# First constants, table loads, output products, an early weight split and the router logits moved in a fused decoder layer

## The chip, the cores and the metric

The kernel runs as one launch on the 8 cores of one Trainium2 chip, with one batch element on each core. The cores exchange nothing. The metric is the device time of the slowest core, in microseconds (us), as the median of several runs.

## The reference, cut to what matters

Every core computes one decoder layer for 224 tokens of 512 channels, 16 heads of 32, with 750 context tokens. Three sublayers follow each other, each behind a layer norm and added to x.

```python
def reference(x, ctx, ...):
    x = x + attn(_layernorm(x), Wq, Wkv_short, Wkv_long, Wo, mix_weight, decay_factor)
    x = x + xattn(_layernorm(x), ctx, Wq, Wkv, Wo)      # rotary q and k, 750 keys
    x = x + ffn(_layernorm(x), router_w, ...)           # 4 experts, each an attention
    return x
# attn: alpha * softmax(q k_short / sqrt(32) + decay_bias) v_short
#       + (1 - alpha) * softmax(q k_long / sqrt(32)) v_long, then @ Wo
# ffn:  probs = softmax(x @ router_w + router_b); a token belongs to its two best experts;
#       out += probs[e] * (attention among the members of e with wq, wk, wv, wo and biases)
```

## The kernel before

The kernel has two blocks of code. The first, `attentions`, holds self attention (names that begin with `a`) and cross attention (`x`). The second, `experts` (`e`), holds the router and the four experts. Between them all engines meet at a barrier. In each block every engine has a program of its own in a fixed order, and semaphores tie them together; there is no scheduler. TensorE is PE, VectorE DVE, ScalarE ACT, GpSimd POOL; SP only issues DMAs.

Precision is kept by splitting. An fp32 operand becomes a high part, rounded to fp32r, and a low part, which is the operand minus the high part. A product is then three fp32r products (high high, high low, low high). ACT rounds the high part; DVE (first block) or POOL (`e_w_low`, L1253, second block) subtracts.

Products of a projection go through two PSUM banks, `bank0` and `bank1`, in a fixed order of jobs (`BankRing`). A job takes its bank when the job two places before it has been read; the reader says so with `ring.freed`.

**Start.** DVE normalises the two halves of the tokens (`dve_norm_rows`, L278 to L287), PE transposes them, and ACT copies them out as `xnt`. The jobs are then `a.q0`, `a.q1` (plain fp32), `a.ks0`, `a.ks1`, `a.kl0`, `a.kl1` (keys of the short and the long attention) and four value jobs, from split operands. DVE works a small chain of constants for the decay bias (L826 to L840, from the scalars `knobs` and the table `dist`), then the low part of `xnt` (L854), then the low parts of the weights (L849), each behind a job as `split_behind` says:

```python
split_behind = {None: "ks", "a.q0": "kl", "a.ks1": "vs", "a.kl1": "vl"}
```

The low part of a job (`a_q_low` and so on, L860) frees its bank. ACT needs the constants (`bias_ready`) only to scale `a.ks0` and `a.ks1`, PE only for the first scores.

**Tables.** The rotary tables `cos` and `sin` lie over what the weight halves of self attention used, so SP loads them behind the last value job. In SP's queue they stand behind the 24 copies that build the stacks (`load_stack`). PE needs them at the job `x.rk0`, which stands beside the scores of self attention.

**Cross attention.** A stretch of 24 tiles (4 groups `r` of 6 tiles) ends it: PE scores (L1083), ACT exp (L785), PE value products (L207). For the denominators POOL adds tiles in pairs (L705) and PE sums a pair (L1101). The exps and the pair sums lie in the space of `x_k_raw` and `x_k_high`, and the trace shows them by these names. DVE inverts and divides each group (L911, L916, L944), and the last group goes by halves. `pe_output` then multiplies by the output weight, `x.out0` and `x.out1`, four products each, one for each group `r`; DVE adds the result to x and normalises again, one half of the tokens after the other (`dve_residual`), and PE transposes into `st` (L1126).

**Experts.** Sixteen weights (`WEIGHT_ORDER`) of 128x2048 come through five raw slots of `c.w`. Four are loaded during cross attention (`load_expert_weight`). In the second block ACT rounds each (L1264) and POOL subtracts (L1253). ACT also copies `st` twice, as fp32 `raw` for the router logits and as the high part of `xnt`; DVE makes the low part (L1333). PE's program is: logits, then `0.q0`, `0.q1`, `0.k0`, `0.k1` (24 products each), the mask (L1563), `0.v0`, `0.v1`, and the scores of expert 0 (L1485). DVE works out mask and gate from the logits. ACT's program is: round weight (0,0), copy `raw`, round `xnt`, round (0,1), exp of the router, round (0,2), then read `0.q0`.

## Time and profile before

| what | us |
|---|---|
| runs: median, lowest, highest | 426.42, 423.33, 440.2 |
| the profiled execution: its own time | 423.47 |
| its span, slowest core (5) of 412.1 to 421.7 | 421.7 |
| busy of the span, PE, PEld | 369.6, 262.9 |
| busy of the span, DVE, ACT, POOL | 225.6, 144.3, 128.1 |

The span of a core runs from its first to its last instruction, and 1.77 us of the execution's time lie outside it. PEld is TensorE loading weights, which goes on beside the products. "Granted clock" is the share of TensorE's full speed that it was given. In a timeline row the bracket holds the idle time of the engine just before, and what ended it.

### The profile page before, as it was taken

Reading aid. Unit: us, or ns where it says so; the run is one execution under the profiler, and the core shown is the slowest. Engines: PE = TensorE matmul, PEld = TensorE weight load, DVE = VectorE, ACT = ScalarE, POOL = GpSimd, SP = SyncE. Lnnn points to the kernel's source line nnn. Section 1 sums busy time; section 2 is a strip of 40 time slices with the busy share of each in tenths; the row PEclk is TensorE's granted clock in tenths of the full one; section 3 lists DMA queues with packets and bytes.
Section 4 is the critical chain, followed back from the end, with each engine's and each line's share of the span. In section 5 each row is a group of like instructions: output and inputs, shape, how many; then the busy total and the mean of one; then the engine's idle time right before and its main releaser. Section 6 shows DMA issues by size and latency. Waiting matters only on the chain. (4 is left out here: it accounts for less than half of the span.)

```text
span 421.7 us, 7406 instructions; the slowest of 8 cores (412.1 to 421.7 us)
## 1 busy us (share of the span) xinstructions
PE 369.6 (88%) x3206; PEld 262.9 (62%) x3206; DVE 225.6 (54%) x344; ACT 144.3 (34%) x160; POOL 128.1 (30%) x74
## 2 busy tenths in 40 slices
PE   1799999999989898889876999999999999496756
PEld 1797766666438455555525989768867886264424
DVE  4563469167653495462366235286558654844451
ACT  1633200435331104334608473643263126003400
POOL 3005015343002003333507889534364004000300
PEclk9999999999999899687995999999999999876858
DMA  7988795000596502024007966524400000000001
GB/s 217 343 291 200 179 286 173 3 2 2 102 213 129 131 2 100 2 101 164 40 0 198 299 238 227 129 88 101 101 2 2 2 2 2 2 0 2 2 0 44
DMA packets 10864, 43.39 MB, mean 103 GB/s; under 512 B 2704, under 2 KB 3184, under 8 KB 7280
## 3 DMA queue, kind: packets, MB, share of 16 engines
q1 hardware_dynamic: 10448, 41.54, 34.6%
q0 software_dynamic: 384, 1.38, 1.5%
q8 instruction: 25, 0.41, 0.4%
q14 instruction: 7, 0.06, 0.0%
HBM read 32.22 MB, written 0.46 MB: 77 GB/s over the span
## 5 line engine op out<-in xcount | busy, mean ns | idle before, releaser
L1253 POOL TENSOR_TENSOR e_w_low<-w,e_w_high 128x2048 fp32r<-128x2048 f32 x16 | 73.5, 4604 | 97.3 <-ACT e_w_high L1264 97.3
L138 PE MATMUL bank<-e_xnt,e_w_high 128*128 128x224 f32 x256 | 46.2, 285 | 0.7 <-POOL e_w_low L1253 0.7
L1284 ACT ACTIVATE e_p<-st,e_mask 112x1792 f32<-112x1792 f32 x16 | 28.1, 1756 | 50.5 <-PE st L1523 50.5
L138 PEld LDWEIGHTS bank<-e_xnt,e_w_high 128*128 128x128 f32 x256 | 40.6, 199 | 2.4 <-issue 2.2
L1376 DVE TENSOR_REDUCE e_neg_max<-st 112x8 f32<-112x1792 f32 x16 | 32.4, 2022 | 16.5 <-PE st L1489 16.4
L1415 DVE RECIPROCAL e_recip<-pv 128x224 f32<-128x224 f32 x16 | 24.9, 1557 | 28.1 <-PE pv L1545 27.8
L924 DVE TENSOR_REDUCE neg_max<-st 112x1 f32<-112x752 f32 x32 | 29.1, 938 | 20.0 <-PE st L1051 20.0
L138 PE MATMUL bank<-e_xnt,e_w_low 128*128 128x224 f32 x128 | 35.9, 281 | 0.0
L1264 ACT CAST e_w_high<-w 128x2048 fp32r<-128x2048 f32 x16 | 30.3, 1899 | 7.4 <-PE bank L138 4.9
L138 PE MATMUL bank<-e_w_high,e_o_split 128*112 128x512 f32 x64 | 23.6, 434 | 4.5 <-issue 4.5
L1051 PE MATMUL st<-x_k_stack,q_stack 96*112 96x376 f32 x64 | 21.4, 431 | 4.7 <-DVE neg_max L924 4.2
L138 PEld LDWEIGHTS bank<-e_xnt,e_w_low 128*128 128x128 f32 x128 | 25.4, 199 | 0.0
L1485 PE MATMUL st<-e_k,e_q 32*112 32x224 f32 x256 | 19.0, 385 | 7.1 <-DVE e_neg_max L1376 7.1
L1519 PE MATMUL st<-e_q,e_k 32*112 32x224 f32 x256 | 20.3, 406 | 4.9 <-ACT e_p L1284 2.7
L705 POOL TENSOR_TENSOR x_k_high<-x_k_raw 125x896 f32<-125x896 f32 x6 | 12.5, 2090 | 37.5 <-ACT x_k_raw L785 37.5
L982 PE MATMUL bank<-w,x_ctx 128*125 128x512 f32 x48 | 23.7, 621 | 0.0
L978 PE MATMUL bank<-x_ctx,w 128*128 128x375 f32 x64 | 23.4, 480 | 0.0
L785 ACT ACTIVATE x_k_raw<-st 125x896 f32<-125x896 f32 x18 | 16.5, 917 | 19.3 <-PE st L1083 19.3
L1545 PE MATMUL pv<-e_p,e_v 112*32 112x224 f32 x256 | 20.3, 393 | 2.7 <-DVE e_o_split L1419 2.7
L138 PE MATMUL bank<-e_w_high,e_xnt 128*112 128x512 f32 x64 | 21.6, 402 | 0.0
L1051 PEld LDWEIGHTS st<-x_k_stack,q_stack 96*112 96x112 f32 x64 | 10.6, 198 | 16.7 <-DVE neg_max L924 12.2
L1545 PE MATMUL pv<-e_p,ones 112*32 112x224 f32 x256 | 20.1, 388 | 0.0
(191 smaller groups left out, 741.4 us busy)
## 6 DMA issues: line engine op xcount, KB each, us to landing
w<-in_e_w_q SPq DMA_DIRECT2D x4, 1024.0 KB, 6.5
w<-in_e_w_k SPq DMA_DIRECT2D x4, 1024.0 KB, 5.7
w<-in_e_w_v SPq DMA_DIRECT2D x4, 1024.0 KB, 5.2
w<-in_e_w_out SPq DMA_DIRECT2D x16, 256.0 KB, 5.6
x_k_stack<-x_k_high SPq DMA_DIRECT2D x8, 375.0 KB, 6.7
x_ctx<-in_ctx_t SPq DMA_DIRECT2D x1, 1500.0 KB, 23.4
x_k_stack<-x_k_raw SPq DMA_DIRECT2D x4, 375.0 KB, 6.5
w<-in_a_w_q SPq DMA_DIRECT2D x1, 1024.0 KB, 8.3
```

The lines of the kernel that those rows point to most:

```text
L138: mm = pe.matmul(o, a, b, start=(i == 0), stop=(i == len(products) - 1))
L924: dve.tensor_reduce(c.neg_max[:, 0, q, M * r + m:M * r + m + 1], c.st[job_slot(i)][0:T, :, 0:CHUNK], AX.XY, ALU.max, negate=True).then_inc ...
L978: mm = pe.matmul(bank[:, 0:HALF], x_w["k"][:, k, m * 128:(m + 1) * 128], ctx_sb[:, k, part], start=(k == 0), stop=last)
L982: mm = pe.matmul(bank[0:CK, :], ctx_sb[:, k, j * CK:(j + 1) * CK], x_w["v"][:, k, :], start=(k == 0), stop=last)
L1051: mm = pe.matmul(c.st[job_slot(k)][0:T, h, 0:CHUNK], q_stack[0:SPLIT_ROWS, r, m, q * T:(q + 1) * T], k_stack[0:SPLIT_ROWS, r, m, h * (C - ...
L1253: pool.tensor_tensor(w_low[:, i], c.w[:, RAW_SLOTS[j % RAWS], :, :], w_high[:, i].bitcast(F32), ALU.subtract).then_inc(w_ready, 1)
L1264: act.copy(w_high[:, i], c.w[:, RAW_SLOTS[j % RAWS], :, :]).then_inc(w_rounded, 1)
L1284: act.activation(p_sb[0:T, n % slots].rearrange("p r a n -> p r (a n)"), c.st_all[0:T, :, 0:2 * L], ACT.Exp, bias=mask[:, e, i % QT:i % QT ...
L1376: dve.tensor_reduce(neg_max[:, q, :, 2 * pair:2 * pair + 2], c.st_all[0:T, :, 0:2 * L].rearrange("p r (a n) -> p r a n", a=2), AX.X, ALU.m ...
L1415: chain.link(dve.reciprocal(recip[:], bank[:, L:2 * L]))
L1519: pe.matmul(c.st_all[0:T, r, a * L:(a + 1) * L], qk["k"][rows_of(r), e % 2, m, t * T:(t + 1) * T], qk["q"][rows_of(r), e % 2, m, :], start ...
L1545: mm = pe.matmul(c.pv[m % NPV][rows_of(r), sums * L:(sums + 1) * L], left, p_sb[0:T, n % slots, r, a, :], start=(t == 0 and not sums), sto ...
```

## The change

It touches five places.

1. The chain of constants on DVE becomes `prepare_bias()` and runs behind the job `a.q1`; the split of the weight `kl` moves behind `a.q1` too, on ACT and on DVE.
2. Tensors are laid out anew, so that the tables lie over the halves of `vs` alone, and SP waits for `a.vs1` instead of the last value job.
3. `x.out0` and `x.out1` take the products of the groups 0 to 2 first and wait for the last division only ahead of the fourth.
4. The first expert weight, (0,0), is split in the first block: ACT rounds it in four pieces behind the exps of the tiles 12, 13, 14 and 16, DVE subtracts two pieces each at the tiles 18 and 19. POOL begins with (0,1), and SP no longer waits for the split of (0,0) before it loads into that slot.
5. In the second block ACT rounds `xnt` first, one bank of `st` after the other, DVE makes the low part bank by bank, ACT copies `raw` after that, and PE works `0.q0` ahead of the logits.

```diff
-        split_behind = {None: "ks", "a.q0": "kl", "a.ks1": "vs", "a.kl1": "vl"}
+        split_behind = {None: "ks", "a.q1": "kl", "a.ks1": "vs", "a.kl1": "vl"}
...
+        first_weight_at = [R // 2 * group_tiles + i for i in (0, 1, 2, 4)]
...
-                wait_done(sp, ring, values_a[-1])
+                wait_done(sp, ring, "a.vs1")
...
+                    if i in first_weight_at:
+                        k = first_weight_at.index(i)
+                        act.wait_ge(c.raw_loaded[0], raw_landed(0))
+                        act.copy(c.w_first[0][:, k, :], w[:, RAW_SLOTS[0], k, :]).then_inc(c.first_high, 1)
...
+                    if job == "a.q1":
+                        prepare_bias()
                     split_behind_job(job)
...
+                    if what == "tile" and i - (R - 1) * group_tiles in range(0, 2):
+                        for k in range(2 * (i % 2), 2 * (i % 2) + 2):
+                            dve.wait_ge(c.first_high, k + 1)
+                            dve.tensor_tensor(c.w_first[1][:, k, :], w[:, RAW_SLOTS[0], k, :],
+                                              c.w_first[0][:, k, :].bitcast(F32), ALU.subtract).then_inc(c.first_split, 1)
...
-                    pe.wait_ge(last_divided, q + 1)
-                    pe_output(pe, ring, f"x.out{q}", q, [x_w["out"]], [o_sb])
+                    job = f"x.out{q}"
+                    take_bank(pe, ring, job)
+                    for r in range(R):
+                        if r == R - 1:
+                            pe.wait_ge(last_divided, q + 1)
+                        mm = pe.matmul(ring.bank(job)[0:T, :], o_sb[:, r, q * T:(q + 1) * T], x_w["out"][:, r, :],
+                                       start=(r == 0), stop=(r == R - 1))
+                    mm.then_inc(ring.ready, 1)
...
-                    if j >= RAWS:
-                        sp.wait_ge(w_ready, j - RAWS + 1)
+                    if j > RAWS:
+                        sp.wait_ge(w_ready, j - RAWS)
...
-                for j, (e, i) in enumerate(WEIGHT_ORDER):
-                    pool.wait_ge(w_rounded, j + 1)
+                for j, (e, i) in list(enumerate(WEIGHT_ORDER))[1:]:
+                    pool.wait_ge(w_rounded, j)
...
-                round_weight(0, 0)
-
-                st = c.st[0][:, :, 0:2 * L]
-                act.copy(halves_of_banks(raw[:]), st).then_inc(raw_ready, 1)
-                act.copy(halves_of_banks(xnt[:, 0, :, :]), st).then_inc(split_high, 1)
+                for b in range(2):
+                    act.copy(halves_of_banks(xnt[:, 0, :, :])[:, b, :], c.st[0][:, b, 0:2 * L]).then_inc(split_high, 1)
+                for b in range(2):
+                    act.wait_ge(split, b + 1)
+                    act.copy(halves_of_banks(raw[:])[:, b, :], c.st[0][:, b, 0:2 * L]).then_inc(raw_ready, 1)
...
+                pe.wait_ge(split_high, 2)
+                take_bank(pe, ring, "0.q0")
+                for m in range(2):
+                    products = [(half[:, k, m * 128:(m + 1) * 128], xnt_parts[0][:, k, :]) for k in range(KC) for half in w[0]]
+                    products += [(w[0][0][:, k, m * 128:(m + 1) * 128], xnt_parts[1][:, k, :]) for k in range(KC)]
+                    for i, (left, right) in enumerate(products):
+                        if i == 2 * KC:
+                            pe.wait_ge(split, 2)
...
-                pe.wait_ge(split, 1)
-                for job in early:
+                for job in early[1:]:
                     do(f"0.{job}")
```

On DVE, at the start of self attention, this stands before (`a_exp_scale`, `a_distances` and `a_diagonal` end the chain of constants, `a_w_low` is the low part of a weight):

```order
L838 CAST a_distances<-a_dist 112x448
L840 TENSOR_SCALAR a_diagonal<-ident,a_slope_high 112x112
L854 TENSOR_TENSOR a_xnt_low<-xnt_rot,a_xnt_high 128x896
L849 TENSOR_TENSOR a_w_low<-w,a_w_high 128x2048
L860 SCALAR_TENSOR_TENSOR a_q_low<-bank,a_q_high 128x448
L849 TENSOR_TENSOR a_w_low<-w,a_w_high 128x2048
L860 SCALAR_TENSOR_TENSOR a_q_low<-bank,a_q_high 128x448
L860 SCALAR_TENSOR_TENSOR a_ks_low<-bank,a_key_scale,a_ks_high 128x448 x2
```

and this now:

```order
L287 TENSOR_SCALAR xn<-x_sb,mean_var,rstd 112x512
L868 TENSOR_TENSOR a_xnt_low<-xnt_rot,a_xnt_high 128x896
L863 TENSOR_TENSOR a_w_low<-w,a_w_high 128x2048
L874 SCALAR_TENSOR_TENSOR a_q_low<-bank,a_q_high 128x448 x2
L840 TENSOR_SCALAR a_slope<-a_knobs 128x1
L841 TENSOR_SCALAR a_slope<-a_slope 128x1
L842 CAST a_slope_high<-a_slope 128x1
L843 TENSOR_SCALAR a_is_flat<-a_slope 128x1
```

The low parts of `xnt` and of the weight `ks` come ahead of the constants, and so do both low parts of q; the 13 instructions of the constants follow, and only then the split of `kl` and the low parts of `ks`.

On PE, at the end of cross attention (`o` is the divided result, `w` the output weight; in brackets what an instruction waits for), before:

```order
L207 MATMUL pv<-x_k_high,ones 32x224 x4
L138 MATMUL bank<-w,o 112x512 [waits x_last_divided,ax_bank_free0,x_pv_free,x_w_loaded_out]
L138 MATMUL bank<-w,o 112x512 x3
L138 MATMUL bank<-w,o 112x512 [waits ax_bank_free1,x_last_divided]
L138 MATMUL bank<-w,o 112x512 x3
L1126 MATMUL st<-ident,xn 128x112 [waits last_normed]
L1126 MATMUL st<-ident,xn 128x112 x3
```

and now:

```order
L207 MATMUL pv<-x_k_high,ones 32x224 x4
L1147 MATMUL bank<-w,o 112x512 [waits ax_bank_free0,x_pv_free,x_w_loaded_out]
L1147 MATMUL bank<-w,o 112x512 x2
L1147 MATMUL bank<-w,o 112x512 [waits x_last_divided]
L1147 MATMUL bank<-w,o 112x512 [waits ax_bank_free1]
L1147 MATMUL bank<-w,o 112x512 x2
L1147 MATMUL bank<-w,o 112x512 [waits x_last_divided]
L1153 MATMUL st<-ident,xn 128x112 [waits last_normed]
L1153 MATMUL st<-ident,xn 128x112 x3
```

Three of the four products of a half need only the groups that were divided earlier; the wait for `x_last_divided` has moved to the fourth.

On PE, at the start of the experts (`e_raw` feeds the logits), before:

```order
L1448 UNCONDITIONAL_BRANCH [waits barrier_Pool_Activation_PE_DVE_SP_release]
L138 MATMUL pv<-router_w,e_raw 112x4 [waits e_raw_ready,router_loaded]
L138 MATMUL pv<-router_w,e_raw 112x4 x7
L138 MATMUL bank<-e_xnt,e_w_high 128x224 [waits e_w_ready,e_split]
L138 MATMUL bank<-e_xnt,e_w_high 128x224
L138 MATMUL bank<-e_xnt,e_w_low 128x224
```

and now, from the last products of `0.q0` on (the first of the 24 waits for `e_split_high` alone):

```order
L1590 MATMUL bank<-e_xnt,w_first_low 128x224
L1590 MATMUL bank<-e_xnt,w_first_high 128x224 [waits e_split]
L1590 MATMUL bank<-e_xnt,w_first_high 128x224 x3
L138 MATMUL pv<-router_w,e_raw 112x4 [waits e_raw_ready,router_loaded]
L138 MATMUL pv<-router_w,e_raw 112x4 x7
L138 MATMUL bank<-e_xnt,w_first_high 128x224 x2
L138 MATMUL bank<-e_xnt,w_first_low 128x224
```

The logits have moved behind `0.q0`, and neither `0.q0` nor `0.q1` waits for `e_w_ready`, the semaphore of POOL's splits.

## Rows read from the trace of the kernel before

**Rows 1.** Spans and mean granted TensorE clock of two cores.
```profile
core 3: 412.6 us, clock 0.950
...
core 5: 421.7 us, clock 0.927
```

**Rows 2.** The chain that ended last, core 5: start us, us, what.
```profile
222.57 1.91 ACT e_w_high L1264
224.55 4.53 POOL e_w_low L1253
...
229.22 12.95 PE bank L138 x96
```

**Rows 3.** Timeline, core 5: start us, us, engine, line, op, tiles [idle before <-releaser].
```profile
11.37 8.07 PE L138 MATMUL bank<-xnt_rot,w 128*128 128x224 f32 x32 [0.68 <-ACT xnt_rot L258]
...
14.94 0.15 DVE L826 TENSOR_SCALAR a_slope<-a_knobs 128x1 f32<-128x1 f32 x1 [5.32 <-DMA a_knobs<-in_decay]
...
17.29 1.08 DVE L854 TENSOR_TENSOR a_xnt_low<-xnt_rot,a_xnt_high 128x896 fp32r<-128x896 f32 x1
...
18.29 2.29 DVE L849 TENSOR_TENSOR a_w_low<-w,a_w_high 128x2048 fp32r<-128x2048 f32 x1
19.57 0.54 ACT L724 ACTIVATE a_q_high<-bank 128x448 fp32r<-128x448 f32 x1
20.50 0.62 DVE L860 SCALAR_TENSOR_TENSOR a_q_low<-bank,a_q_high 128x448 fp32r<-128x448 f32 x1
21.03 2.28 DVE L849 TENSOR_TENSOR a_w_low<-w,a_w_high 128x2048 fp32r<-128x2048 f32 x1
...
21.26 0.34 PE L138 MATMUL bank<-a_xnt_high,a_w_high 128*128 128x224 f32 x1 [1.82 <-DVE a_q_low L860]
```

**Rows 4.** Timeline of TensorE's first scores, SP's table load, and TensorE's wait.
```profile
43.55 0.27 PE L184 MATMUL st<-a_k_stack,q_stack 96*112 96x224 f32 x1
...
51.05 0.45 SPq L604 DMA_DIRECT2D x_sin<-in_sin  x1
...
56.62 0.87 PE L972 MATMUL bank<-x_k_raw,x_rot 128*128 128x375 f32 x2 [0.66 <-issue]
```

**Rows 5.** Timeline of the end of cross attention.
```profile
199.35 0.92 ACT L785 ACTIVATE x_k_raw<-st 125x896 f32<-125x896 f32 x1 [0.60 <-PE st L1083]
...
205.67 2.09 POOL L705 TENSOR_TENSOR x_k_high<-x_k_raw 125x896 f32<-125x896 f32 x1 [0.56 <-ACT x_k_raw L785]
...
208.01 0.56 PE L1101 MATMUL pv<-x_k_high,ones 125*32 125x224 f32 x8
...
208.76 0.56 PE L207 MATMUL pv<-x_k_high,ones 125*32 125x224 f32 x8
...
210.81 7.09 PE L138 MATMUL bank<-w,o 128*112 128x512 f32 x16 [1.49 <-DVE o L944]
```

**Rows 6.** Timeline of the start of the experts.
```profile
225.42 3.12 PE L138 MATMUL pv<-router_w,e_raw 128*112 128x4 f32 x16 [3.12 <-ACT e_raw L1290]
...
227.12 2.04 DVE L1336 CAST e_ones_row<-e_one 112x128 fp32r<-112x128 f32 x1
...
229.91 1.88 ACT L1264 CAST e_w_high<-w 128x2048 fp32r<-128x2048 f32 x1
...
234.22 0.79 ACT L1272 ACTIVATE e_q<-bank,e_bq 128x224 f32<-128x224 f32 x2 [2.44 <-PE bank L138]
...
248.06 0.65 PE L1485 MATMUL st<-e_k,e_q 32*112 32x224 f32 x8
```

**Rows 7.** Page, the span in 40 slices of 10.5 us: granted TensorE clock.
```profile
PEclk9999999999999899687995999999999999876858
```

**Rows 8.** Windows, core 5: PE, PEld, DVE, ACT, POOL busy (count), clock, DMA, GB/s.
```profile
229.20:233.20 4.00, 3.98 (x19) 4.00 (x20) 3.41 (x30) 2.00 (x2) 4.00 (x1) 0.50 1.01 324
233.20:242.00 8.80, 8.80 (x79) 8.80 (x79) 1.61 (x6) 4.15 (x7) 7.45 (x3) 0.99 1.06 290
```

**Rows 9.** The same windows' columns, core 3.
```profile
221.90:227.70 5.80, 5.74 (x27) 5.77 (x28) 5.05 (x36) 2.23 (x4) 5.80 (x2) 0.50 1.00 356
```

More of the change, by code:

```diff
@@ L416, in __init__ @@
         self.rstd = sb("rstd", [T, QT])
+        self.first_high, self.first_split = (ctx.enter_context(nc.semaphore(f"first_{what}"))
+                                             for what in ("high", "split"))
         self.xn = sb("xn", [T, QT, D])
@@ L428, in __init__ @@
         self.raw_loaded = [ctx.enter_context(nc.semaphore(f"raw_loaded{i}")) for i in range(RAWS)]
+        with ExitStack() as first_scope:
+            self.w_first = [first_scope.enter_context(nc.sbuf_tensor(f"w_first_{half}", [128, KC, D], F32R))
+                            for half in ("high", "low")]
 def attentions(nc, c, x_in, a_weights, mix, decay, dist_in, ident_in, ctx_in, x_weights, cos_in, sin_in, rot_in,
@@ L1189, in experts @@
         chained = new_sem("dve_chain")
-        w_high, w_low = (sb(f"w_{half}", [128, 4, KC, D], F32R) for half in ("high", "low"))
+        sb("first_room", [128, 2, KC, D], F32R)
+        w_high, w_low = ([first[:]] + [sb(f"w_{half}{i}", [128, KC, D], F32R)[:] for i in range(1, 4)]
+                         for half, first in zip(("high", "low"), c.w_first))
         xnt = sb("xnt", [128, 2, KC, L], F32R)
@@ L1449, in _ @@
             def _(pe):
-                w = [[half[:, i, :, :] for half in (w_high, w_low)] for i in range(4)]
+                w = [[half[i] for half in (w_high, w_low)] for i in range(4)]
                 xnt_parts = [xnt[:, half, :, :] for half in range(2)]
@@ L1454, in wait_weight @@
                 def wait_weight(e, i):
-                    pe.wait_ge(w_ready, WEIGHT_ORDER.index((e, i)) + 1)
+                    if (e, i) != (0, 0):
+                        pe.wait_ge(w_ready, WEIGHT_ORDER.index((e, i)))
                 def do(job):
```

63 lines of the change are left out of this document (35 added, 28 removed).

## The prediction

> **What bounds the kernel now.** I read the spans of all cores first. The execution took 423.47 us, and the slowest core, 5, spans 421.7 of them; core 3 spans 412.6 at a granted clock of 0.950 against 0.927 [rows 1]. The cores run the same program, so 9.1 us between them are clock, not work. From the page's busy shares the reader sees PE at 88% and every other engine at 54% or less: PE is the bound on the average, and a change gains only where PE waits or runs at the lower level. So the second view is the chain that ended last, around the seam of the two blocks. It goes through ACT and POOL, a rounding of 1.91 us and a subtraction of 4.53 us, before PE may start the 96 products of the first expert [rows 2]. The third view is the timeline, at three places where PE is idle ahead of a product that the change touches: 1.82 us at 21.26 [rows 3], 0.66 at 56.62 [rows 4], 1.49 at 210.81 [rows 5]. The fourth is the windows, for the pace of a product at either clock level [rows 8, 9].
>
> **Part 1, constants behind `a.q1`.** PE ends the products of q at 11.37 + 8.07 = 19.44 and goes on at 21.26, when DVE has freed the bank of `a.q0` [rows 3]. DVE was late because the constants held it from 14.94 to 17.29, 2.35 us, ahead of the low part of `xnt` [rows 3]. Without them the low part of ks ends at about 20.58 - 2.35 = 18.2 and the low part of `a.q0` by 19.0, so PE starts ks at 19.6, 1.66 us earlier. That is the upper bound, and most of it is given back: the constants now stand ahead of the split of kl. ACT ends the high part of `a.q1` at 19.57 + 0.54 = 20.11 [rows 3]; DVE takes 0.53 for the low part (start to start, 20.50 to 21.03), 2.35 for the constants and 2.2 for the split (18.29 to 20.50), which is 25.2, then 0.62 for the low part of `a.ks0`, whose bank `a.kl0` takes. `a.kl0` starts at about 26.0. Before, it started after 48 products of 8.80/79 = 0.111 us [rows 8], at 21.26 + 5.35 = 26.6. The gain is 0.6. After that DVE's steps hang on PE's again, and PE has no gap. Queued behind the constants on DVE are just that split and the ks parts; ACT's wait for `bias_ready` ends by about 22.6, when `a.ks0` is done at about 22.3, and costs PE nothing beyond that. Bounds: 0.3 and 1.66; I take 0.6.
>
> **Part 2, table loads.** PE waits 0.66 us for them at `x.rk0` [rows 4]. But the wait that is relaxed had ended long before: the scores behind the last value job begin at 43.55, and the load of `sin` is issued at 51.05 [rows 4], because the stack copies stand ahead in SP's queue. I cost the relaxed wait at nothing. The stack copies may start up to 1.7 us earlier with part 1, but they share the transfers' pace, and PE comes 0.6 earlier too. Bounds: 0.6 lost, 0.66 gained; I take 0.
>
> **Part 3, output products.** The last value product begins at 208.76 and ends at 209.32; the output products begin at 210.81 [rows 5]. Eight products in 7.09 us are 0.89 each, so the three that no longer wait fill 209.4 to 212.0, and the division has ended by 210.8. PE is 1.4 us earlier, and DVE's residual and norm behind it are bound by this start. Bounds 1.2 and 1.49; I take 1.4.
>
> **Part 4, first weight split in cross attention.** ACT gets four roundings of 128x512. The trace has none; a quarter of the 1.91 us of 128x2048 is 0.48 [rows 2] and an exp of 896 columns is 0.92 [rows 5]. I take 0.6. The gap ahead of an exp of the tile stretch is 0.60 at 199.35 [rows 5], so ACT is late by some tenths at most, and catches up, since it waits for PE at every tile. DVE gets four subtractions, a quarter of 2.29 each plus something, 0.7 us [rows 3], in a stretch where it is idle. What they can hurt is POOL. The rounding of 128 columns at 227.12 took DVE 2.04 us [rows 6], until 229.16, while POOL subtracted until 229.08 [rows 2]: they do hold each other up. POOL's last pair begins at 205.67, takes 2.09, and PE uses it at 208.01 [rows 5]. That leaves 0.25 us. If each subtraction waits for a pair and then holds the next, the fourth lands at 205.7, POOL's last pair ends at 208.5, and PE loses 0.5. Bounds 0 and 0.7; I take 0.2 lost.
>
> The Trainium skill, page "SBUF — State Buffer", says of the port pair that VectorE and GpSimd share that it is an exclusive lock which the loser waits for until the other's instruction ends, also for a VectorE operation with two inputs in SBUF against a GpSimd one that reads it. By that rule the loss would be the full 0.5 us, and the sum would be 0.3 less; the row at 227.12 bears the rule out for a rounding.
>
> **Part 5, the start of the experts.** I count from the release of the barrier, 222.57 [rows 2]. Before, the scores of expert 0 begin at 248.06 [rows 6], 25.5 us later. Now ACT rounds two banks of `xnt`, 0.5 each by half of the exp of 0.92 [rows 5], and `0.q0` starts at 1.1. In between lie no weight and no POOL. But the granted clock is 0.50 here, and 19 products take 4.00 us, 0.21 each, against 0.111 at 0.99 [rows 8]. Core 5 got its clock back 4.0 us after its first expert product, core 3 only after 5.8 [rows 8, 9]. With 4.9 in between, `0.q0` ends at 6.1. The logits took 3.12 at the lower level [rows 6]; at the full one they take between half of that and all of it, 2.4. They end at L = 8.5. (4.0 and 1.56 give 7.3; the lower level throughout gives 9.3.)
>
> The next wait is `0.k0`, which takes the bank of `0.q0`. ACT reads that bank only after the rounding of (0,2), which stands behind the router's exp. From the end of the logits at 228.54 to the end of that rounding at 231.79 [rows 6] it took 3.25, of which 0.6 was DVE's held-up rounding (until 229.16), now over in time; so 2.7, plus 0.79 to read the bank and 0.1. `0.k0` starts at L + 3.6, and 0.9 us of idle PE appear behind `0.q1`. The weight (0,1) is ready at 4.1 + 4.6 = 8.7 and does not bind. (The biases that the reading waits for had landed by 234.22 [rows 6], 11.7 on this count at the latest.) Then two jobs, 48 x 0.111 = 5.35, and mask and values as before, from 242.17 [rows 2] to 248.06, 5.9. The scores begin at L + 14.85 = 23.35, and the gain is 25.5 - 23.35 = 2.1. Bounds by L alone: 1.3 and 3.3. The mask needs some 30 small instructions on DVE, each like the 0.15 at 14.94 [rows 3] with a pause behind it, about 6 us from the logits, and PE takes it at L + 9.0; (0,2) is ready at L + 7.3, PE needs it at L + 9.3. SP's earlier load of (1,2) stands behind the biases in the same queue. From here on PE goes through as before, so the gain stays.
>
> **Sum.** 0.6 + 0 + 1.4 - 0.2 + 2.1 = 3.9 us, and 423.47 - 3.9 = 419.6. The profiled execution lies 2.95 below the median of the runs shown, 426.42, and beside the lowest, 423.33. With all terms at their ends, the gain is 1.5 to 7.1.
>
> **The rivals.**
>
> *The lower clock lasts (B).* `0.q0` is followed by logits that stream four columns a product. Before, 3.12 us of logits did not raise the clock; it rose only 4.0 to 5.8 us into the dense products [rows 6, 8, 9]. If `0.q0`'s 5.1 us do not raise it either and the logits break what it began, `0.q1` runs at 0.21 too: L = 9.3, `0.q1` ends at 13.9 to 14.4, the clock is back 13.3 to 15.1 after the barrier, `0.k1` ends between 19.3 and 20.2, and the scores begin at 25.2 to 26.1. Part 5 is then worth between 0.3 gained and 0.6 lost. At 0.3 lost the sum is 1.5, and the time 422.0. For it: the clock stands at 0.50 through the logits. Against it: `0.q0` alone is longer than the 4.0 of core 5.
>
> The Trainium skill, "TensorE: Matmul & The Clock Gate", Part 1, says that the lower level is the default and that sustained activity releases it. By it both cases are possible, and B is where the logits break the activity.
>
> *No core loses its clock in cross attention (C).* The page's row of slices has 6, 8 and 7 between 168 and 200 us on core 5 [rows 7]; core 3 kept its clock and spans 9.1 less [rows 1]. If the new timing spares all eight cores, the slowest looks like core 3: 412.6 + 1.77 - 3.9 = 410.5. Against it: the change moves nothing but 0.6 us ahead of that stretch, and it needs eight cores at once.
>
> *The tile stretch loses its clock (D), the slower side.* Place: the tiles 12 to 23, from 189 to 209. If the roundings on ACT or the held-up pairs on POOL make PE wait in tile after tile, PE may fall to the lower level and stay there through the rest of the stretch. It decides from the point where ACT is late by more than its 0.60 gap or POOL by more than 0.25. The price is one such loss as between core 5 and core 3, at most 9.1: 419.6 + 9.1 = 428.7, 1.2% above before. Against it: the waits reckoned above are 0.5 us in all.
>
> *The edits only move waits (E).* Part 1 gives back all, part 3 stays, the bank of `0.q0` comes late: 1.0 us of gain, 422.5.
>
> **How the numbers follow.** Forecast 0.52, B 0.24, E 0.07, C 0.07, D 0.07, other 0.03. The forecast's own range is 423.47 less 1.5 to 7.1, 416.4 to 422.0. The range given must also hold B and E and the 3 us by which the runs shown differ, so it goes to 426.5; downwards it goes to 412.5, between forecast and C. A measurement of this kernel tells 2% from no change, some 8.5 us. Only C passes that downwards, with a little of the rest: 0.09. D alone does not reach it upwards; 0.04 for D with a second loss. Within 2%: 0.87.
>
> **What would show each step.** Right: PE starts `a.ks0` within 0.3 of the end of q, and a gap of about 1 us stands ahead of `a.kl0` instead; the products of `x.out0` follow the last value product at once; the first expert product comes 1.1 us after the barrier; the bank of `0.q0` makes PE wait about 1 us ahead of `0.k0`; from the barrier to the scores it is about 23.4 us. Wrong: POOL's last pair later than PE's use of it by more than 0.5; a granted clock of 0.5 beyond the logits (B), or between the tiles 12 and 23 on more cores than before (D); the wait at `x.rk0` gone or over 1 us; or a gain of the seam that is lost again at a weight of a later expert.

## The result and the profile after

The changed kernel took 419.51 us, median of 21 runs (417.23 to 423.83), against 424.04 (419.81 to 440.2, 21 runs) for the kernel before. The ratio is 0.9945, 95% interval 0.9919 to 0.9972: 2.3 us less, 1.2 to 3.4. (The two medians differ by 4.5 us, since they hold slow runs, in which one half of the chip has a lower clock than the other, and the kernel before had more of them; the ratio leaves these out.) The forecast was 3.9 us less, within 2% of before. That the time came out so near to the 419.6 forecast is in part luck: the gain was 2.3 and not 3.9, and the parts that make it up are not the ones that I had reckoned.

The profiled execution took 418.44 us. The spans of all cores, as in [rows 1]:

```profile
core 0: 408.5 us, clock 0.967
...
core 2: 416.6 us, clock 0.938
core 3: 411.5 us, clock 0.941
```

Core 2 is now the slowest, core 3 a typical one, and core 0 the one that lost least clock. To see where time went, I took the same stations on all eight cores of both traces, and the mean over the cores of each stretch between two of them. The end is here the issue of the last store; a core's span goes on for 2.4 us behind it.

| stretch, mean of 8 cores | before | after | difference |
|---|---|---|---|
| first product of q to first of ks | 9.92 | 8.42 | -1.50 |
| to the first scores of self attention | 22.98 | 23.34 | +0.36 |
| to the first scores of cross attention | 99.10 | 98.76 | -0.34 |
| to the first output product of cross attention | 64.55 | 61.32 | -3.23 |
| to the first transpose of the new norm | 7.36 | 7.39 | +0.03 |
| to the barrier | 4.68 | 4.38 | -0.30 |
| barrier to the first scores of expert 0 | 26.05 | 25.46 | -0.59 |
| to the end | 168.75 | 170.52 | +1.77 |

Two lines of it contradict the forecast: the experts' start gained 0.6, not 2.1, and the tail (from the first scores of expert 0 on) lost 1.8. The lines add up to 3.8 us less, while the runs gave 2.3: a pair of executions holds what the clock happened to do in each of them too.

**The start.** The timeline of core 2, for [rows 3]; the columns are start, duration, engine, line, operation, tiles, and the idle time before with what ended it:

```profile
20.15 0.42 PE L138 MATMUL bank<-a_xnt_high,a_w_high 128*128 128x224 f32 x1
...
23.97 2.28 DVE L863 TENSOR_TENSOR a_w_low<-w,a_w_high 128x2048 fp32r<-128x2048 f32 x1
...
26.17 1.27 DVE L874 SCALAR_TENSOR_TENSOR a_ks_low<-bank,a_key_scale,a_ks_high 128x448 fp32r<-128x448 f32 x2
...
26.99 0.34 PE L138 MATMUL bank<-a_xnt_high,a_w_high 128*128 128x224 f32 x1 [1.17 <-DVE a_ks_low L874]
```

PE starts ks at once behind q, and a gap of 1.17 us stands ahead of `a.kl0` instead, as reckoned (about 1).

**Cross attention.** Core 3, where [rows 5] had no such work: ACT's last rounding, DVE's subtractions and POOL's pairs.

```profile
187.45 0.62 ACT L798 CAST w_first_high<-w 128x512 fp32r<-128x512 f32 x1
189.02 8.21 DVE L959 TENSOR_TENSOR w_first_low<-w,w_first_high 128x512 fp32r<-128x512 f32 x4
189.08 2.58 POOL L713 TENSOR_TENSOR x_k_high<-x_k_raw,x_k_high 125x896 f32<-125x896 f32 x1 [0.66 <-ACT x_k_high L793]
191.74 2.43 POOL L713 TENSOR_TENSOR x_k_high<-x_k_raw 125x896 f32<-125x896 f32 x1
194.40 2.28 POOL L713 TENSOR_TENSOR x_k_high<-x_k_raw,x_k_high 125x896 f32<-125x896 f32 x1 [0.23 <-ACT x_k_high L793]
197.06 2.13 POOL L713 TENSOR_TENSOR x_k_high<-x_k_raw 125x896 f32<-125x896 f32 x1 [0.38 <-ACT x_k_raw L793]
```

Four subtractions take 8.21 us together. POOL's pairs grow from 2.1 to 2.58 us, and each later pair starts closer behind its exp, so the delay is used up: the last pair takes 2.13 again, and PE does not wait for it. The shortest stretch from the first scores of cross attention to the output products is 59.64 us here and 59.64 without part 4 (e7).

The output products (part 3), core 3:

```profile
198.75 0.39 DVE L932 TENSOR_TENSOR o<-recip,pv 128x224 f32<-128x224 f32 x1
200.16 0.56 PE L207 MATMUL pv<-x_k_high,ones 125*32 125x224 f32 x8
200.65 1.11 PE L1147 MATMUL bank<-w,o 128*112 128x512 f32 x2
```

They follow the last value products at once; the wait of 1.49 us is gone on all eight cores.

**The start of the experts.** Core 3, for [rows 6], with the barrier at 212.42:

```profile
213.44 0.56 PE L1590 MATMUL bank<-e_xnt,w_first_high 128*128 128x224 f32 x1 [1.29 <-ACT e_xnt L1317]
...
218.71 0.40 PE L138 MATMUL pv<-router_w,e_raw 128*112 128x4 f32 x2
...
222.55 0.21 ACT L1323 ACTIVATE e_probs<-e_shifted 112x8 f32<-112x8 f32 x1 [4.74 <-DVE e_shifted L1379]
222.66 1.88 ACT L1293 CAST e_w_high<-w 128x2048 fp32r<-128x2048 f32 x1
224.45 0.78 ACT L1301 ACTIVATE e_q<-bank,e_bq 128x224 f32<-128x224 f32 x2
```

and the windows of PE on the same core (length, busy with count, granted clock, share of the DMA engines, GB/s), for `0.q0`, the logits, `0.q1` and what follows, as in [rows 8, 9]:

```profile
213.40:218.70 5.30, 5.26 (x24) 0.50 0.81 244
218.70:221.50 2.80, 2.80 (x17) 0.50 0.99 290
221.50:226.50 5.00, 5.00 (x25) 0.50 1.02 392
226.50:232.00 5.50, 5.50 (x51) 0.99 0.99 210
```

The clock is at the lower of its two levels (1.2 GHz) through `0.q0`, the logits and `0.q1`, and comes back 14.2 us after the barrier (14.0 to 14.2 on six cores). The scores begin at 238.15, 25.7 after it. Six cores show 25.6 to 25.8, core 1 26.4. Core 0 got its clock back inside `0.q0`:

```profile
214.10:217.30 3.20, 3.17 (x15) 0.50 0.79 227
217.30:218.50 1.20, 1.20 (x12) 0.94 0.99 273
218.50:220.00 1.50, 1.50 (x19) 1.00 1.03 279
```

There the scores begin 23.21 us after the barrier, where the forecast had 23.35.

**The tail.** Windows of the last expert on a core of before (4), on core 3 of after, and on core 5 of before:

```profile
377.00:385.00 8.00, 6.67 (x82) 0.57 0.01 2
385.00:394.00 9.00, 6.12 (x124) 1.00 0.01 2
394.00:405.00 11.00, 6.57 (x46) 0.53 0.00 0
```

```profile
373.00:384.00 11.00, 9.27 (x106) 0.53 0.01 1
384.00:390.00 6.00, 4.26 (x84) 1.00 0.01 3
390.00:404.00 14.00, 8.40 (x57) 0.52 0.00 0
```

```profile
383.00:394.00 11.00, 9.25 (x98) 0.53 0.01 1
394.00:400.00 6.00, 4.34 (x88) 1.00 0.01 3
400.00:414.00 14.00, 8.32 (x57) 0.52 0.00 0
```

The work is the same; the two stretches at the lower level are 3 us longer each on core 3 of after than on core 4 of before. Core 5 of before has the long ones too, so the change alone does not make them.

### The profile page after: what moved, and what is told of

Same layout as the page of the kernel before. It is cut to its first block and busy times, and to the rows that moved or that the text cites. A ratio compares the mean times of both kernels' runs of the same rounds, so it can differ in the third digit from the quotient of the medians.

```text
span 416.6 us, 7412 instructions; the slowest of 8 cores (408.5 to 416.6 us)
## 1 busy us (share of the span) xinstructions
PE 366.7 (88%) x3206; PEld 263.2 (63%) x3206; DVE 231.8 (56%) x349; ACT 144.7 (35%) x165; POOL 124.7 (30%) x73
## 5 line engine op out<-in xcount | busy, mean ns | idle before, releaser
L1282 POOL TENSOR_TENSOR e_w_low<-w,e_w_high 128x2048 fp32r<-128x2048 f32 x12 | 55.2, 4607 | 95.6 <-ACT e_w_high L1293 95.6
L999 PE MATMUL bank<-x_ctx,w 128*128 128x375 f32 x64 | 24.7, 502 | 0.0
L1293 ACT CAST e_w_high<-w 128x2048 fp32r<-128x2048 f32 x12 | 22.7, 1898 | 4.8 <-PE bank L138 4.8
L1072 PE MATMUL st<-x_k_stack,q_stack 96*112 96x376 f32 x64 | 19.5, 394 | 5.3 <-DVE neg_max L940 4.7
L294 DVE TENSOR_REDUCE neg_max<-st 112x4 f32<-112x896 f32 x16 | 17.2, 1088 | 10.0 <-PE st L166 8.9
L1003 PE MATMUL bank<-w,x_ctx 128*125 128x512 f32 x48 | 22.5, 595 | 0.0
L138 PE MATMUL bank<-e_xnt,e_w_high 128*128 128x224 f32 x128 | 22.1, 277 | 0.0
L138 PE MATMUL bank<-e_xnt,w_first_high 128*128 128x224 f32 x112 | 21.7, 298 | 0.0
L793 ACT ACTIVATE x_k_raw<-st 125x896 f32<-125x896 f32 x18 | 16.5, 918 | 13.5 <-PE st L1104 13.3
L690 POOL TENSOR_TENSOR x_k_raw<-x_k_raw,x_cos 128x375 f32<-128x375 f32 x8 | 7.3, 913 | 45.0 <-PE bank L993 45.0
L138 PEld LDWEIGHTS bank<-e_xnt,e_w_high 128*128 128x128 f32 x128 | 19.6, 192 | 0.8 <-issue 0.6
```

Of the source, the lines that this page charges most:

```text
L138: mm = pe.matmul(o, a, b, start=(i == 0), stop=(i == len(products) - 1))
L999: mm = pe.matmul(bank[:, 0:HALF], x_w["k"][:, k, m * 128:(m + 1) * 128], ctx_sb[:, k, part], start=(k == 0), stop=last)
L1003: mm = pe.matmul(bank[0:CK, :], ctx_sb[:, k, j * CK:(j + 1) * CK], x_w["v"][:, k, :], start=(k == 0), stop=last)
L1282: pool.tensor_tensor(w_low[i], c.w[:, RAW_SLOTS[j % RAWS], :, :], w_high[i].bitcast(F32), ALU.subtract).then_inc(w_ready, 1)
L1293: act.copy(w_high[i], c.w[:, RAW_SLOTS[j % RAWS], :, :]).then_inc(w_rounded, 1)
```

## The experiments

All are timed against the kernel before on their own chip. A ratio is set by the slowest of eight cores, so beside it stands the mean span of all cores over the timed runs that the ratio counts. It was 415.4 to 415.5 us for the kernel before with e1 to e11, and 419.0 with e12, on a later call.

| run | ratio (95%) | mean span |
|---|---|---|
| e5 changed kernel again | 0.9923 (0.9878 to 0.9968) | 413.2 |
| e1 part 1 undone | 1.0058 (1.0017 to 1.0098) | 415.4 |
| e2 part 3 undone | 1.0034 (0.9996 to 1.0073) | 414.5 |
| e7 parts 1 to 3 alone | 0.9928 (0.9888 to 0.9968) | 413.7 |
| e6 eight subtractions | 1.0028 (0.9995 to 1.0061) | 417.9 |
| e3 logits first | 0.9937 (0.9900 to 0.9975) | 411.4 |
| e4 both q jobs first | 0.9844 (0.9774 to 0.9914) | 409.2 |
| e8 products in the seam's gaps | 0.9957 (0.9922 to 0.9992) | 414.0 |
| e9 = e4 and e8 | 0.9785 (0.9715 to 0.9855) | 407.0 |
| e10 = e9, and in the tail's gaps | 0.9623 (0.9574 to 0.9671) | 400.6 |
| e11 = e9, tables earlier | 0.9829 (0.9787 to 0.9871) | 407.7 |
| e12 = e10, part 1 undone | 0.9630 (0.9579 to 0.9681) | 403.9 |

The intervals overlap for many pairs; the traces decide more than the ratios do. The scatter of the runs gives a mean span a standard error of some 0.3 us, 0.5 for e4 and e11, so a difference of two of them is clear from about 0.9 us on. e4 and e9 rest on three runs each.

**e5, the changed kernel as a measure for the others.**

> The changed kernel itself, as the measure for the other three runs beside it. Ratio to the kernel before 0.992 to 0.997. Its profiled execution again shows on most cores 25.7 us from the barrier to the first scores of the experts and on one or two 23.2, by when the granted clock comes back.

Its mean span is 2.3 us below before. In its trace (423.67 us, one of its longer executions) five cores show 25.7 us from the barrier to the scores, and three 23.2, 23.5 and 24.1, one more than expected: how long the clock stays down differs from execution to execution.

It goes by where the clock falls. The five traces with this start of the experts (after, e1, e2, e5, e6) have 40 cores. On 19 the clock fell 0.37 to 0.78 us after the barrier; there it came back 14.0 to 14.4 after it, and the scores began at 25.6 to 25.9. On the other 21 it fell ahead of the barrier or 0.79 to 0.96 after it, and came back inside `0.q0` or just behind it, 4.2 to 6.7 after the barrier. The scores then began at 22.6 to 24.3, and on four cores, where it fell a second time in the wait ahead of `0.k0`, at 25.5 to 27.4.

**e1, part 1 undone.**

```diff
-        split_behind = {None: "ks", "a.q1": "kl", "a.ks1": "vs", "a.kl1": "vl"}
+        split_behind = {None: "ks", "a.q0": "kl", "a.ks1": "vs", "a.kl1": "vl"}
...
+                prepare_bias()
                 dve.wait_ge(xnt_rounded, 1)
...
-                    if job == "a.q1":
-                        prepare_bias()
                     split_behind_job(job)
```

> The changed kernel with the constants ahead of the low part of xnt again, and the split of kl behind a.q0 again. Theory 1 (the part is worth the 0.6 us reckoned): the ks products start 1.4 us later, the gap of 1.2 us ahead of the first kl product is gone, the scores of self attention begin 0.6 later, and the time is 0.6 us above the changed kernel's. Theory 2 (PE then waits for the rotation tables at x.rk0, whose landing does not follow PE): the scores begin 0.6 later, x.rk0 not; the time is the same within 0.2. Theory 3: the constants' delay on DVE costs more than reckoned, over 1.2 us.

Against the trace of after, the ks products start 1.4 us later behind the first product of q, the gap ahead of kl is gone, and the scores begin 0.4 later; against that of e5 they begin 0.7 later (medians). The mean span is 2.2 us longer. Theory 1 fits the trace up to the scores, theory 3 the spans.

**e12, the same in a kernel whose clock stays up later on.** Its base is e10, below.

> The kernel of e10, whose granted clock stays up from the seam to the end, with part 1 undone (constants ahead of the low part of xnt, split of kl behind a.q0). What is still open is whether part 1 is worth the 0.6 to 1.0 us that the traces show up to the first scores, or the 2.2 us by which the mean span of e1's cores lies above the changed kernel's. Theory 1 (0.6 to 1.0, the rest was clock in other stretches): ratio to before 0.964 to 0.966, mean span of the cores 1 us above e10's 400.6. Theory 3 (2 us or more, through waits that follow from the later start): mean span 402.5 or more, and the trace shows where between the first scores and cross attention PE comes later.

The ratio does not tell it from e10 (0.9630 against 0.9623). Its mean span is 3.3 us above e10's, but the kernel before was 3.5 us longer beside it too: against that, e12 gains 15.1 us and e10 14.9. The two ran on different chips, and the trace of e12 holds what no other trace here does: on six cores the granted clock stood at 0.81 for 2 to 15 us at a time, as on core 4 from about the first scores of expert 0 on:

```profile
236.00:251.00 15.00, 15.00 (x148) 13.42 (x148) 7.06 (x5) 7.07 (x7) 13.79 (x4) 0.81 0.97 325
```

So e12 does not size part 1, and it stays open between theory 1 and 3; that it is worth nothing in this setting is not ruled out either. The trace shows a mechanism that I had left out. Core 2 of e12, first its timeline, then a window:

```profile
22.87 0.52 PE L138 MATMUL bank<-a_xnt_high,a_w_high 128*128 128x224 f32 x1 [3.76 <-DVE a_q_low L875]
```

```profile
21.00:28.00 7.00, 5.13 (x24) 5.17 (x25) 4.45 (x4) 1.73 (x2) 0.00 (x0) 0.52 0.97 322
```

With the constants in front PE waits 1.0 to 3.8 us ahead of ks. On the four cores where it waits 2.0 or more, its clock then falls to 0.5, on the others not. It fell on three of eight in the trace of before, with waits of 1.8 to 2.3, and on one of eight in e1, with 1.9, though another core of e1 waited 2.2 and kept its clock. With part 1 it fell there on no core of the eleven traces that I have.

**e2, part 3 undone.**

```diff
-                    job = f"x.out{q}"
-                    take_bank(pe, ring, job)
...
+                    pe.wait_ge(last_divided, q + 1)
+                    pe_output(pe, ring, f"x.out{q}", q, [x_w["out"]], [o_sb])
```

> The changed kernel, each output product of cross attention waiting ahead for the division of its rows again. Theory 1: from the last value product to the barrier it is 1.4 to 1.5 us longer, and the time 1.4 above the changed kernel's. Theory 2 (a shorter idle stretch ahead of the output products keeps PE's clock or loses it elsewhere): the same place costs 1.4 us, but the time moves by less than 0.7 or by more than 2.5.

The wait of 1.49 us is back, and the shortest stretch from the first scores of cross attention to the output products grows from 59.64 to 61.20. From the first transposes to the barrier it is 0.3 to 0.4 longer on the seven cores where the clock falls ahead of the barrier. But the clock that falls earlier also comes back earlier: on five of these the scores begin 22.6 to 23.3 us after the barrier (on the other two it falls a second time). The mean span is 1.3 us longer, which is theory 1; the traced execution, with 413.4, is no longer than that of the changed kernel, 413.2.

**e7, parts 1 to 3 alone**, the kernel before with those hunks of the change.

> The kernel before with the parts 1, 2 and 3 alone: no weight split in cross attention, the start of the experts as before. Theory 1 (the recorded sizes: parts 4 and 5 are worth 1.9 us): ratio to before 0.995 to 0.996, 1.9 us above the changed kernel. Theory B (parts 4 and 5 are worth 0.3 where the clock stays at 0.50 through the logits and 0.q1, 2.9 where not): 0.3 to 1.0 us above the changed kernel; from the barrier to the scores 26.1.

0.5 us above the changed kernel in mean span, which is within the error, and 25.5 from barrier to scores against 25.7 (medians). The 1.9 of theory 1 is ruled out, and B's price for parts 4 and 5 together fits; its 26.1 from barrier to scores did not come. On seven cores the clock falls 0.5 to 1.0 after the barrier, where it fell ahead of it on six cores of before (26.1 to 26.3). Where the clock falls 0.4 to 0.8 us after the barrier, the parts 4 and 5 thus buy nothing: 25.4 to 25.6 without them, 25.6 to 25.9 with them.

**e6, twice the subtractions.**

```diff
                             dve.wait_ge(c.first_high, k + 1)
+                            chain.link(dve.tensor_tensor(xnt_rot[:, 0:D], w[:, RAW_SLOTS[0], k, :],
+                                                         c.w_first[0][:, k, :].bitcast(F32), ALU.subtract))
```

> The changed kernel with each of DVE's four subtractions of the first weight in cross attention preceded by a copy of itself that writes to a dead tile: eight instead of four. Theory 1 (DVE and POOL hold each other off the port one instruction at a time): each added one takes 2.1 to 2.6 us where a pair runs, delays the pairs by 0.6 each, 2.4 in all; POOL has 0.57 of slack a pair, so its last pair ends up to 1.5 us late, PE waits 0.3 to 1.5 us in the tiles 20 to 23, and the time rises by that. Theory 2 (POOL's slack takes it up, as in the changed kernel): no wait of PE, time the same within 0.3. Rival D: PE's waits drop its clock in the tile stretch, 3 us or more.

It costs 4.7 us of mean span, by a way that none of the three had. The timeline of core 5:

```profile
196.08 2.47 DVE L961 TENSOR_TENSOR w_first_low<-w,w_first_high 128x512 fp32r<-128x512 f32 x1
198.39 2.12 POOL L713 TENSOR_TENSOR x_k_high<-x_k_raw 125x896 f32<-125x896 f32 x1 [0.39 <-ACT x_k_raw L793]
198.47 2.58 DVE L959 TENSOR_TENSOR xnt_rot<-w,w_first_high 128x512 f32<-128x512 f32 x1
201.09 0.69 DVE L961 TENSOR_TENSOR w_first_low<-w,w_first_high 128x512 fp32r<-128x512 f32 x1
...
203.03 1.56 DVE L927 RECIPROCAL recip<-pv 128x112 f32<-128x112 f32 x2
204.63 0.39 DVE L932 TENSOR_TENSOR o<-recip,pv 128x224 f32<-128x224 f32 x1
205.11 0.65 PE L1149 MATMUL bank<-w,o 128*112 128x512 f32 x1 [3.07 <-issue]
```

A subtraction takes 2.5 us beside a pair and 0.69 once the pairs are over. POOL's last pair is on time. It is DVE's own queue that is late: the divisions stand behind the subtractions, and PE waits 3.07 us for the one that begins at 204.63 ahead of `x.out0`. On three cores the clock fell in that wait, and the output products took 10.2 to 10.4 us instead of 7.35.

**e3, the logits first.** ACT copies `raw` ahead of rounding `xnt`.

```diff
+                pe.wait_ge(raw_ready, 2)
+                for q in range(QT):
+                    mm = pe_products(pe, c.pv[1][0:T, q * E:(q + 1) * E], ...
...
                 pe.wait_ge(split_high, 2)
                 take_bank(pe, ring, "0.q0")
```

> The changed kernel with the logits ahead of 0.q0 (ACT copies raw first, then rounds xnt); the first weight stays split in cross attention. Theory B (the logits behind 0.q0 break the activity, so that the granted clock of 0.50 lasts through 0.q0, the logits and 0.q1, 14 us after the barrier, on seven of eight cores): logits from 1.0 to 4.2 after the barrier, then four dense jobs, clock back 4.0 to 5.8 after the first, scores 22.7 to 23.5 us after the barrier against 25.7 in the changed kernel; time 2 to 3 us below the changed kernel's. Rival (the clock comes back at a time after the barrier, whatever PE does; or the start is bound by the weights): scores 25 to 28 after the barrier, time equal or up to 2 us above.

Scores 22.9 to 25.1 us after the barrier, median 24.0, and a mean span 1.8 below the changed kernel's. Moving the logits back ahead, the opposite of what the change did, gains: dense products behind them bring the clock back, 7.3 to 10.6 us after the barrier, which is B. The range is wider than the 22.7 to 23.5 expected.

**e4, both q jobs first.**

```diff
+                do("0.q1")
                 pe.wait_ge(c.router_loaded, 2 * DMA)
...
                 round_weight(0, 1)
+                round_weight(0, 2)
+                act.wait_ge(loaded_qk, 2 * DMA)
+                channels("0.q0")
+                channels("0.q1")
                 act.wait_ge(shifted_ready, 1)
                 act.activation(probs[:], shifted[:], ACT.Exp).then_inc(probs_ready, 1)
-                round_weight(0, 2)
-                act.wait_ge(loaded, 4 * DMA)
-                channels("0.q0")
-                channels("0.q1")
...
```

> The changed kernel with 0.q0 and 0.q1 ahead of the logits; ACT rounds (0,1) and (0,2) and reads the banks of q ahead of the router's exp, and waits there for the biases of q and k alone. Theory B: 48 products in a row bring the clock back 4.0 to 5.8 after the first of them, the logits run at the full clock in 1.6 us, scores 21.2 to 22.5 after the barrier, time 3 to 4.5 us below the changed kernel's. Rival (the logits' four columns drop the clock again also behind 48 products): scores at 23.5 to 25.5. Rival (the mask becomes late, since the logits end near 10.5 and DVE needs 5.2 for it): a gap ahead of the mask product of over 1 us.

Scores at 22.5 on six cores and 21.1 on two; mean span 4.0 below the changed kernel's. PE has no gap ahead of the mask product, so the second rival did not come. What the order of the products gave and what ACT's order and its shorter wait gave, this run does not tell apart. Core 3 has its clock back in `0.q1`, and the logits run at 1.00 in 1.7 us:

```profile
213.80:219.10 5.30, 5.28 (x25) 0.50 0.94 207
219.10:222.30 3.20, 3.20 (x25) 0.83 0.92 253
222.30:224.00 1.70, 1.70 (x19) 1.00 0.99 280
```

**e8, products in the seam's gaps.** They write a PSUM bank that nobody reads; the output is unchanged.

```diff
+                    if q == 0:
+                        pe.wait_ge(c.first_split, KC)
+                        for _ in range(12):
+                            pe.matmul(c.st[1][:, 1, :], c.w_first[0][:, 0, 0:128], c.w_first[0][:, 0, :],
+                                      start=True, stop=True)
...
+                for _ in range(4):
+                    pe.matmul(c.st[1][:, 1, :], w[0][0][:, 0, 0:128], w[0][0][:, 0, :], start=True, stop=True)
                 pe.wait_ge(split_high, 2)
```

> The changed kernel with 12 products of 128x512 whose result nobody reads between the two groups of transposes ahead of the barrier, and 4 behind the barrier ahead of 0.q0, where PE has nothing to do. Theory B (the clock falls at the seam because PE is idle there, and the logits keep it down): the granted clock stays at or returns to 1.00 earlier, 0.q0 takes 2.7 us instead of 5.2 and the logits 1.6 instead of 3.1; scores 19 to 22.5 us after the barrier against 25.7; time 3 us or more below the changed kernel's, less what the rest of the seam (the bank of 0.q0, the biases) takes back. Rival (the clock falls whatever is in the gap): 0.50 as before from 213 to 227, time the same or 0.3 above.

Both halves of theory B are in the trace, and so is a loss. Core 3:

```profile
214.10:221.30 7.20, 7.20 (x65) 1.00 0.92 255
221.30:225.10 3.80, 0.05 (x1) 0.88 0.98 345
225.10:231.00 5.90, 5.82 (x27) 0.50 1.03 286
```

```profile
224.25 1.46 ACT L1306 ACTIVATE e_q<-bank,e_bq 128x224 f32<-128x224 f32 x4 [2.83 <-DMA e_bv<-in_bv]
225.18 0.74 PE L138 MATMUL bank<-e_xnt,e_w_high 128*128 128x224 f32 x2 [3.83 <-ACT e_q L1306]
```

`0.q0`, the logits and `0.q1` run at the full clock in 7.2 us. Then `0.k0` waits 3.8 us for its bank, since ACT's reading of it waits for the bias `bv`, which lands 11 us after the barrier. In that wait the clock falls after all, and the scores come 26.0 to 28.0 after the barrier, not the 19 to 22.5 expected. The mean span is 0.8 above the changed kernel's instead of 3 or more below.

**e9, both together:** the edits of e4 and e8.

> The changed kernel with 0.q0 and 0.q1 ahead of the logits, ACT's readings of their banks ahead of the router's exp and behind the biases of q and k alone, and the 12 and 4 products that nobody reads at the seam. Theory B with the second wait named (e8 kept the clock up to the end of the logits, and lost it in the 3.8 us in which 0.k0 waited for the bank of 0.q0): 0.q0, 0.q1 and the logits take 2.7, 2.7 and 1.6 us from 1.0 after the barrier, 0.k0 waits for the weight (0,1) until 8.7, the scores begin at 19.5 to 21; time 2 us or more below that of e4's order alone, so a ratio to before of 0.975 to 0.983. Rival (the clock falls anyway behind the barrier): scores at 22.5 as in e4, ratio 0.984.

The scores begin 20.3 us after the barrier on seven of eight cores (22.0 on core 4), as theory B with the second wait has it; mean span 6.2 below the changed kernel's.

**e10, the tail too.**

```diff
+                def warm(e, job, n):
+                    if e == last:
+                        take_bank(pe, ring, job)
+                        for _ in range(n):
+                            pe.matmul(ring.bank(job)[:], w[0][0][:, 0, 0:128], w[0][0][:, 0, :], start=True, stop=True)
...
+                warm(last, f"{last}.out0", 18)
                 for q in range(QT):
                     do(f"{last}.out{q}")
```

> As e9, and in the last expert products of 128x512 that nobody reads in five waits of PE: 22 in the 6.0 us ahead of the second scores, 8, 4 and 6 in waits of 2.2, 1.3 and 1.8 us, 18 in the 4.5 us ahead of the last output products. Theory (the clock falls in the tail because PE waits there): granted clock near 1.00 from 350 us to the end, from the first scores to the end 163 to 167 us instead of 168 to 171, ratio 1% below e9's. Rival (they delay the work behind them, or the waits are DVE's chain and not the clock): the same or up to 2 us longer than e9.

From the first scores of expert 0 to the end it takes 162.8 us on every core, to 0.03 (163 to 167 were expected), where the changed kernel took 169.2 to 170.9. Core 3:

```profile
360.00:380.00 20.00, 18.23 (x242) 1.00 0.01 2
380.00:399.00 19.00, 14.20 (x110) 1.00 0.08 25
399.00:402.00 3.00, 0.00 (x0) 0.58 0.01 2
```

This version beats both kernels: 405.51 us in its runs, 0.9623 of before.

**e11, the tables earlier.** The loads of `cos` and `sin` between the third and the fourth stack.

> As e9, with the loads of cos and sin issued between the third and the fourth stack copies instead of behind all of them. Theory (PE's wait at x.rk0, 0 to 2.5 us by core, is for these tables): the wait is gone on all cores, x.rk0 begins 12.2 us after the first scores everywhere, time 0.5 to 1.5 us below e9. Rival (the fourth stack comes late instead, or the time the tables take moves the stacks' landing): a wait of 1 us ahead of the last group's scores, time the same.

The rival holds: the wait at `x.rk0` is gone on all cores, but on four of them PE now waits 0.2 to 2.3 us for the fourth stack, and the mean span is not below e9's.

```profile
56.17 0.42 PE L184 MATMUL st<-a_k_stack,q_stack 96*112 96x224 f32 x1 [1.99 <-DMA a_k_stack<-a_ks_low]
```

## Why the prediction was right, and where its steps were not

*What bounds.* Clock sets the cores of before apart: up to its last store core 4 was 37.5 us at 0.50 and spans 412.1, core 5 61.4 us and spans 421.7. That nothing else does was too much said: the DMA wait at `x.rk0` differs by core as well, by 0 to 2.5 us after the change and up to 3.5 in other traces. The clock was the larger part of this case, and I reckoned with it in too few places.

*Part 1, 0.6.* Its mechanism is right: on the five cores of before that kept their clock, the first scores come 32.40 us after the first product of q, and 31.76 after the change. Missed: the clock that the wait costs. The three other cores of before took 33.74. So the term is 0.65 on most cores and 2.0 on some, 1.15 in the mean of this pair of traces, and at most the 2.2 of e1's mean span; e12 leaves it open.

*Part 2, 0.* Right: nothing shows a gain or a loss. The wait at `x.rk0` was 0 to 2.3 us by core before and is 0 to 2.5 after. It is DMA time, for moving the loads ahead moved the wait to the stack (e11).

*Part 3, 1.4.* Right: 1.56 in the trace, 1.3 in e2's mean span. What it gives can come off again at the clock behind it: without it the clock fell ahead of the barrier on seven of eight cores (e2), with it on one of eight in the trace of after and on three in e5. So the terms of the parts 3 and 5 can't simply be added, as the prediction does.

*Part 4, 0.2 lost.* It measured 0 in cross attention: 59.64 with it and without it. The Trainium skill, page "SBUF — State Buffer", Who interferes with whom, has a VectorE operation with two inputs in SBUF and a GpSimd one that reads SBUF wait for each other's whole instruction; the trace agrees, 2.5 us for a subtraction beside a pair against 0.69 alone. But my price for it, 0.5 us of PE, took POOL as the one that is late. POOL catches up; DVE's division of the third group is next. It ended 1.5 us ahead of `x.out0` on seven cores of after, and that is what part 4 has to spare: in e6 it came 4.5 us later, and PE waited 3.07.

*Part 5, 2.1.* This is the step that failed. I took `L` as 8.5 with the clock back after 4.9 us of `0.q0`. On one core of eight the scores came within 0.14 us of the forecast, and there two misses cancel: the logits end 7.0 after the barrier, and `0.k0` starts 4.7 behind them instead of 3.6. On six others rival B came, with its price: clock back 14.0 to 14.2 after the barrier (B had 13.3 to 15.1), scores at 25.7 (B had 25.2 to 26.1). On core 1 the clock came back 6.7 after the barrier and fell again in the wait ahead of `0.k0`: 26.4. I gave B a chance of 0.24 on the ground that `0.q0` is longer than the 4.0 us of one core of before; core 3 of before needed 5.8, more than `0.q0` has, as six of its eight cores did (5.2 to 5.8), and these should have carried the chance. But length alone does not decide it: the 19 of 40 cores that took B (see e5) are those whose clock fell 0.37 to 0.78 us after the barrier. Why it falls there on one core and elsewhere on another, no run shows. The term is 0.5 with a standard error of 0.4, not 2.1 (e7, parts 4 and 5 together). The wait ahead of `0.k0`, 0.9, shows on cores 0 and 1 alone, as 1.94 and 2.29: on core 0 half of it is the bias `bv`, which I had ruled out.

*"From here on PE goes through as before, so the gain stays."* Wrong in this trace: 1.8 us are lost in the tail. The work did not change and the lower clock lasted longer. e10 shows that this clock follows PE's waits there. It is not parts 4 and 5: e7, without them, has a tail of 171.1 us on six cores, and e2, with them, one of 168.3 to 168.9 on six. Here too the place of the fall decides. In the twelve traces without products in the tail's gaps (96 cores, all but e10 and e12) the clock first falls 117.2 to 120.6 us behind the first scores of expert 0. Where it falls at 117.7 to 118.5 (42 cores) the tail takes 170.5 to 171.2 us, on every other core 168.2 to 169.8. Six cores of after and one of before, core 5, fall in that stretch. Why the clock falls there on one core and a microsecond later on another stays open.

*Sum.* 3.9 was forecast and 2.3 measured (1.2 to 3.4; 2.3 also in e5's mean span). Part 1 was probably worth more than its 0.6, and parts 4 and 5 together 0.5 instead of 1.9 (e7). What the tail took in the timed runs no trace shows. The 6 of [rows 7] in cross attention lasted less long after, which makes 1.7 of the 3.23 us in that line of the table; no run here shows it to be an effect of the change.

*Rivals.* C did not come: core 4 ran at 0.52 for 14 us of cross attention. D did not come; in e6 the clock fell on three cores, but behind the tiles, in a wait for DVE and not for POOL. E was half right: the edits at the experts' start moved waits.

## What to carry to other kernels

Where TensorE waits ahead of dense work, price the wait twice: as idle time, and as the lower clock behind it. An edit that ends one wait is worth little while the next one drops the clock (e8 against e9). And before crediting a small edit, see on all cores where the clock falls: here a fall some tenths of a microsecond sooner or later moved the scores by 2.5 us. Where a wait can't be taken away, products into a bank that nobody reads hold the clock, if they fit into it: in the tail alone they gave 6.4 us of mean span (e10 against e9), more than the whole change.

## What was not expected of the hardware

- A wait of 3.8 us at full clock was followed by 5.9 us at 0.50 (e8). In the 9.4 us ahead of `0.q0` PE was busy for 4.97, and the clock fell (core 3 of after, 204.0 to 213.4); with the added products it was busy for 9.19 of 9.9, and the clock stayed at 1.00 (e9). The Trainium skill, "TensorE: Matmul & The Clock Gate", Part 1, calls the lower level the default that activity releases; these windows agree.
- The logits at 0.50 did not bring the clock back, and at 1.00 they did not lose it (1.5 to 1.7 us, core 0 of after, e4).
- With the clock held up in seam and tail, the eight cores' spans lie within 5.0 us (397.5 to 402.5) instead of 8.1 in the traced executions; over the timed runs they lie within 4.4 to 7.4 (e10, five runs) and 3.9 to 12.4 (the changed kernel, 20 runs).
- A third level of the granted clock, 0.81, shows in one trace alone, for 2 to 15 us at a time on six cores (e12). In 15 us at 0.81 PE did 148 products there, in the same place at 1.00 179 (e10, core 4, 234.1 to 249.1).
